# A state-space mixer and feed-forward layer on eight cores: the decay mask built from broadcast cumulative sums

## What was changed

The negated cumulative sum is spilled in f32, 128 columns per head and chunk. For each unit one DMA brings the 1024 values of its 8 heads to all 128 partitions, and the column value of s comes with the tables of the group. VectorE takes max(-L_t, -L_s) in place over 1024 columns, and ScalarE computes exp(-max + (-L_s)), with the second term as its per-partition bias, in eight operations of 128 columns. The two mask matmuls, their loads, the zero fill of their spilled operand and the split into bf16 parts are gone.

```diff
-    mv_sp = dint("mv_sp", NCH * 2 * 64, 1152, BF16)
-    st_sp = dint("st_sp", NCH * 2 * 64, 128, BF16)
-    tab_sp = dint("tab_sp", 4 * 128, 8 * GW, F32)
+    nl_sp = dint("nl_sp", NCH, 64 * 128, F32)
+    tab_sp = dint("tab_sp", 5 * 128, 8 * GW, F32)
...
-    mv = [bfv(O_MV + 2048 * i, 1024) for i in range(2)]
-    st = [bfv(O_ST + 256 * i, 128) for i in range(2)]
-    mvz = bfv(O_HBC, 2048)
+    nl = [f32v(o, 1024) for o in (O_MV, O_DM)]
+    O_NLC = [O_XT2 + 2560 + 512 * i for i in range(2)]
+    nlc = [f32v(o, GW) for o in O_NLC]
+
+    def nl_rows(k):
+
+        return f32v(O_HL + k % 2 * 2048, 512, 64 * (k // 2), 64)
...
-    VA = Steps(sem("v_a"), "min0 min1 scg scm0 scm1")
+    PA = Steps(sem("p_a"), "sc")
+    VA = Steps(sem("v_a"), "clip scg scm0 scm1")
...
-                for q, t in enumerate((t_dtp, t_eL, t_eS, t_s1)):
+                for q, t in enumerate((t_dtp, t_eL, t_eS, t_s1, t_L)):
...
-            elif kind == "mvz":
-                e.wait_ge(g_mv, 1)
-                for k in range(9):
-                    e.dma_start(bass.AP(mv_sp, k * 2048, [[18432, 128], [1, 2048]]), mvz).then_inc(d_mvw, 16)
             elif kind == "mvw":
-                e.wait_ge(d_mvw, 16 * 9)
                 e.wait_ge(v_hl, NCH // 4)
-                for lo in range(2):
-                    src = bass.AP(ar16, lo * 64 * 2 * ARENA_F32 + O_HL // 2,
-                                  [[2 * ARENA_F32, 64], [128, NCH], [1, 128]])
-                    e.dma_start(bass.AP(mv_sp, lo * 64 * 1152, [[1152, 64], [2 * 64 * 1152, NCH], [1, 128]]),
-                                src).then_inc(d_mvw, 16)
-                    e.dma_start(bass.AP(st_sp, lo * 64 * 128, [[128, 64], [2 * 64 * 128, NCH], [1, 128]]),
-                                src).then_inc(d_mvw, 16)
+                for h in range(2):
+                    src = bass.AP(ar32, h * 64 * ARENA_F32 + O_HL // 4, [[ARENA_F32, 64], [128, NCH // 2], [1, 128]])
+                    e.dma_start(bass.AP(nl_sp, h * NCH // 2 * 8192, [[128, 64], [8192, NCH // 2], [1, 128]]),
+                                src).then_inc(d_nlw, 16)
             elif kind == "mv":
                 u, = n
                 if u == 0:
-                    e.wait_ge(d_mvw, 16 * 13)
-                if u < 2:
-                    e.wait_ge(d_mvc, 16 * 4)
-                else:
-                    e.wait_ge(PA.sem, PA.at(u - 2, "m1"))
+                    e.wait_ge(d_nlw, 16 * 2)
+                    e.wait_ge(d_tst, 16 * 5)
+                if u >= 2:
+                    e.wait_ge(AA.sem, AA.at(u - 2, "e1"))
                 g, c = u // NCH, u % NCH
-                e.dma_start(mv[u % 2][0:16, :], bass.AP(mv_sp, c * 147456 + g * 9216, [[73728, 2], [1024, 8], [1, 1024]])
-                            ).then_inc(d_mv[u % 2], 16)
-                e.dma_start(st[u % 2][16:32, :], bass.AP(st_sp, c * 16384 + g * 1024, [[8192, 2], [128, 8], [1, 128]])
-                            ).then_inc(d_mv[u % 2], 16)
+                e.dma_start(nl[u % 2], bass.AP(nl_sp, c * 8192 + g * 1024, [[0, 128], [1, 1024]])).then_inc(
+                    d_nl[u % 2], 16)
...
+                e.dma_start(nlc[g % 2], bass.AP(tab_sp, 4 * 128 * 8 * GW + g * GW, [[8 * GW, 128], [1, GW]])).then_inc(
+                    d_tab[g % 2], 16)
...
-                e.wait_ge(d_mv[u % 2], 32 * (u // 2 + 1))
-                for jb in range(2):
-                    if u > 0:
-                        e.wait_ge(VA.sem, VA.at(u - 1, f"min{jb}"))
-                    e.matmul((PSC, PSD)[jb][0:128, 0:512], st[u % 2], mv[u % 2][:, jb * 512:(jb + 1) * 512],
-                             start=True, stop=True).then_inc(PA.sem, 1)
...
-                for jb in range(2):
-                    e.wait_ge(VA.sem, VA.at(u, f"min{jb}"))
-                    if u > 0:
-                        e.wait_ge(VA.sem, VA.at(u - 1, f"scm{jb}"))
-                    e.activation(m_w[jb], dm_w[jb], AF.Exp).then_inc(AA.sem, 1)
+                e.wait_ge(VA.sem, VA.at(u, "clip"))
+                for j in range(8):
+                    if u > 0 and j % 4 == 0:
+                        e.wait_ge(VA.sem, VA.at(u - 1, f"scm{j // 4}"))
+                    col = u % NCH * 8 + j
+                    ex = e.activation(m_w[j // 4][:, j % 4 * 128:(j % 4 + 1) * 128], nl[u % 2][:, j * 128:(j + 1) * 128],
+                                      AF.Exp, scale=-1.0, bias=nlc[u // NCH % 2][:, col:col + 1])
+                    if j % 4 == 3:
+                        ex.then_inc(AA.sem, 1)
...
+                e.wait_ge(VB.sem, VB.at(0, "d"))
+                e.tensor_scalar(t_L, t_L, -1.0, None, ALU.mult).then_inc(VB.sem, 1)
...
-                v_seq.inc(e.tensor_copy(bfv(O_HL + k * 1024, 512), PSF[:, 0:512]))
-                e.wait_ge(v_seq.sem, v_seq.n)
-                e.tensor_tensor(bfv(O_HL + k * 1024, 512, 64, 64), PSF[64:128, 0:512],
-                                bfv(O_HL + k * 1024, 512, 64, 64), ALU.subtract).then_inc(v_hl, 1)
+                e.tensor_scalar(nl_rows(k), PSF[64 * (k // 2):64 * (k // 2) + 64, 0:512], -1.0, None,
+                                ALU.mult).then_inc(v_hl, 1)
...
-                for jb in range(2):
-                    e.wait_ge(PA.sem, PA.at(u, f"m{jb}"))
-                    if u > 0:
-                        e.wait_ge(AA.sem, AA.at(u - 1, f"e{jb}"))
-                    e.tensor_scalar(dm_w[jb], (PSC, PSD)[jb][:, 0:512], 0.0, None, ALU.min).then_inc(VA.sem, 1)
+                    e.wait_ge(d_tst, 16 * 5)
+                g, c = u // NCH, u % NCH
+                if c == 0:
+                    e.wait_ge(d_tab[g % 2], 32 * (g // 2 + 1))
+                e.wait_ge(d_nl[u % 2], 16 * (u // 2 + 1))
+                e.tensor_tensor(f32ap((O_MV, O_DM)[u % 2], [[128, 8], [1, 128]]),
+                                f32ap((O_MV, O_DM)[u % 2], [[128, 8], [1, 128]]),
+                                f32ap(O_NLC[g % 2] + c * 32, [[1, 8], [0, 128]]), ALU.max).then_inc(VA.sem, 1)
...
-                    if c == 0:
-                        e.wait_ge(d_tab[g % 2], 16 * (g // 2 + 1))
...
-                e.memset(f32v(O_HBC, 1024), 0.0).then_inc(g_mv, 1)
-                for i in range(2):
-                    e.memset(f32v(O_MV + 2048 * i, 512), 0.0).then_inc(g_mv, 1)
-                for i in range(2):
-                    e.memset(f32v(O_ST + 256 * i, 64), 0.0).then_inc(g_mv, 1)
```

More of the change, by code:

```diff
@@ L97, in build_mamba @@
     cst_in = din("cst_in", 128, 512)
-    mv_in = din("mv_in", 32, 1152)
     hbc_sp = dint("hbc_sp", CONV, L, BF16)
-    mv_sp = dint("mv_sp", NCH * 2 * 64, 1152, BF16)
-    st_sp = dint("st_sp", NCH * 2 * 64, 128, BF16)
-    tab_sp = dint("tab_sp", 4 * 128, 8 * GW, F32)
+    nl_sp = dint("nl_sp", NCH, 64 * 128, F32)
+    tab_sp = dint("tab_sp", 5 * 128, 8 * GW, F32)
     gate_sp = dint("gate_sp", II, L, BF16)
@@ L206, in build_mamba @@
     yxd = [f32v(O_YXD + 2048 * i, 512) for i in range(2)]
-    dm_w = [f32v(O_DM + 2048 * i, 512) for i in range(2)]
     m_w = [bfv(O_MW + 1024 * i, 512) for i in range(2)]
@@ L258, in build_mamba @@
     d_wdt, d_tst = sem("d_wdt"), sem("d_tst")
-    d_mvw, d_mvc = sem("d_mvw"), sem("d_mvc")
-    d_mv = [sem(f"d_mv{i}") for i in range(2)]
-    g_mv = sem("g_mv")
+    d_nlw = sem("d_nlw")
+    d_nl = [sem(f"d_nl{i}") for i in range(2)]
     d_wx = [sem(f"d_wx{i}") for i in range(3)]
@@ L285, in build_mamba @@
     p_dt, a_dt = sem("p_dt"), sem("a_dt")
-    VB = Steps(sem("v_tab"), "x one dtp a L S d ca")
+    VB = Steps(sem("v_tab"), "x one dtp a L S d nl ca")
     AB = Steps(sem("a_tab"), "abs exp ln eL eS ed")
@@ L292, in build_mamba @@
     d_tr = [sem(f"d_tr{i}") for i in range(2)]
-    PA = Steps(sem("p_a"), "sc m0 m1")
-    VA = Steps(sem("v_a"), "min0 min1 scg scm0 scm1")
+    PA = Steps(sem("p_a"), "sc")
+    VA = Steps(sem("v_a"), "clip scg scm0 scm1")
     AA = Steps(sem("a_a"), "e0 e1")
@@ L387, in build_mamba @@
     steps += [(t_first + 7.3 + k, 1, ("tr", k)) for k in range(5)]
-    steps += [(t_tab - 2, 1, ("mvz",)), (t_tab + 23.5, 1, ("mvw",)), (t_tab + 26.5, 1, ("mv", 0)), (t_tab + 26.6, 1, ("mv", 1))]
+    steps += [(t_tab + 23.5, 1, ("mvw",)), (t_tab + 26.5, 1, ("mv", 0)), (t_tab + 26.6, 1, ("mv", 1))]
     for u, t in enumerate(t_unit):
@@ L602, in sync_prog @@
                 if g == 0:
-                    e.wait_ge(d_tst, 64)
+                    e.wait_ge(d_tst, 16 * 5)
                 elif g >= 2:
@@ L763, in pe_prog @@
                     e.wait_ge(VB.sem, VB.at(0, "S"))
-                    e.wait_ge(g_mv, 5)
-                    e.wait_ge(d_mvc, 16 * 4)
                 e.wait_ge(a_conv, 6 * (kb + 1))
@@ L1253, in pool_prog @@
                 e.memset(epsc, 1e-5).then_inc(g_cst, 1)
-                e.memset(f32v(O_HBC, 1024), 0.0).then_inc(g_mv, 1)
-                for i in range(2):
-                    e.memset(f32v(O_MV + 2048 * i, 512), 0.0).then_inc(g_mv, 1)
-                for i in range(2):
-                    e.memset(f32v(O_ST + 256 * i, 64), 0.0).then_inc(g_mv, 1)
```

(2 more changed lines are left out.)

## The program it belongs to

```python
# per core: x [2048, 4096]; H = 64 heads of P = 64, N = 128 states, G = 8 groups, K = 4
proj = x @ in_proj_w.T                      # 4096 gate, 6144 hbc, 64 dt
xBC  = silu(causal_conv4(hbc))              # x, B, C
dt_p = softplus(dt + dt_bias); A = -exp(A_log)
state = state * exp(dt_p * A) + dt_p * x (outer) B_t      # for each token
y     = state @ C_t + x * D
yn    = groupnorm(y) * norm_weight * silu(gate)
x = layernorm(x + yn @ out_proj_w.T)
x = layernorm(x + (x @ W_up.T + lora delta of the top-1 expert))
```

## The kernel as it stood

| what | us |
|---|---|
| time, median of 3 runs (lowest to highest) | 4361.95 (4350.35 to 4368.15) |
| the profiled execution's own time | 4346.53 |
| its span (slowest core; fastest core) | 4345.0 (4320.7) |
| PE, PEld busy | 4225.4, 1948.4 |
| DVE, ACT, POOL busy | 2095.3, 1408.3, 1637.5 |

### Profiler output for the unedited kernel

One profiled execution on the slowest core, in us unless ns is written; L12 is line 12 of the kernel. 1 busy time (PEld: TensorE's weight loads), 2 busy tenths in 40 slices (PEclk: granted clock), 3 DMA queues, 4 the chain that ended last, 5 costly groups with the idle time before them and its releaser, 6 DMA issues.

```text
span 4345.0 us, 69585 instructions; the slowest of 8 cores (4320.7 to 4345.0 us)
## 1 busy us (share of the span) xinstructions
PE 4225.4 (97%) x21344; PEld 1948.4 (45%) x21344; DVE 2095.3 (48%) x3480; ACT 1408.3 (32%) x2461; POOL 1637.5 (38%) x1665
## 2 busy tenths in 40 slices
PE   6999999999999999999999799999999999999996
PEld 3544444444444444444444344444444444444442
DVE  0256666666656666666663443323332333233344
ACT  0044555555555555454553111112111111110000
POOL 1034444444444444344433211124441444234455
PEclk9999999999999999999999999999999999999998
DMA  9766656666666666666636778759895888579885
GB/s 162 161 112 125 126 116 127 125 118 128 124 120 126 120 123 126 119 128 118 124 84 132 196 187 206 202 164 245 236 245 167 226 239 233 183 229 262 243 270 198
DMA packets 488630, 725.03 MB, mean 167 GB/s; under 512 B 201576, under 2 KB 320488, under 8 KB 466728
## 3 DMA queue, kind: packets, MB, share of 16 engines
q1 hardware_dynamic: 365224, 262.14, 26.0%
q0 software_dynamic: 33040, 177.64, 25.5%
q10 hardware_dynamic: 90000, 280.80, 19.5%
HBM read 667.85 MB, written 251.13 MB: 212 GB/s over the span
## 4 chain that ended last, share of the span: by engine, by line
PE 90%; DMA 7%; DVE 1%; POOL 1%; issue 1%; SPq 0%; ACT 0%; ACTq 0%; DVEq 0%; POOLq 0%
PE PS L730 50%; PE PS L816 35%; DMA out_fm<-AR 2%; DMA AR<-z_sp 2%; PE PS L775 1%; DMA AR<-wo_bf 1%; DMA AR<-xt 1%; PE PS L789 1%; PE PS L796 1%; PE PS L783 1%; DMA AR<-wu_bf 1%; PE PS L811 1%; DVE AR L1221 0%; POOL AR L1376 0%; PE PS L839 0%
## 5 line engine op out<-in xcount | busy, mean ns | idle before, releaser
L730 PE MATMUL PS<-AR 128*128 128x512 bf16 x10240 | 2258.3, 380 | 22.6 <-DMA AR<-xt 20.9
L816 PE MATMUL PS<-AR 128*128 128x512 bf16 x8192 | 1798.7, 380 | 26.9 <-DMA AR<-wo_bf 26.8
L730 PEld LDWEIGHTS PS<-AR 128*128 128x128 bf16 x10240 | 1002.5, 98 | 1218.0 <-issue 30.2
L816 PEld LDWEIGHTS PS<-AR 128*128 128x128 bf16 x8192 | 802.5, 98 | 1000.6 <-issue 44.0
L1371 POOL TENSOR_TENSOR AR<-AR 128x512 f32<-128x512 f32 x248 | 354.8, 1431 | 1025.8 <-ACT AR L967 1023.0
L1084 DVE SCALAR_TENSOR_TENSOR AR<-AR 128x256 f32<-128x256 bf16 x1152 | 560.1, 495 | 164.6 <-ACT AR L861 80.8
L1172 DVE TENSOR_TENSOR AR<-PS,AR 128x512 f32<-128x512 f32 x256 | 176.8, 691 | 926.6 <-PE PS L816 926.3
L967 ACT ACTIVATE AR<-AR 128x512 f32<-128x512 f32 x256 | 161.2, 630 | 1116.6 <-DVE AR L1172 932.3
L1341 POOL TENSOR_TENSOR AR<-AR 128x512 f32<-128x512 f32 x128 | 161.5, 1262 | 954.9 <-DVE AR L1127 954.9
L1022 DVE CAST AR<-PS 128x512 bf16<-128x512 f32 x320 | 219.5, 686 | 397.6 <-PE PS L730 397.2
L1376 POOL TENSOR_TENSOR AR<-AR 128x512 f32<-128x512 f32 x224 | 301.1, 1351 | 108.8 <-DVE AR L1194 106.0
(11 more groups left out here) (110 smaller groups left out, 2213.8 us busy)
## 6 DMA issues: line engine op xcount, KB each, us to landing
AR<-win_t POOLq DMA_DIRECT2D x160, 512.0 KB, 7.8
AR<-wu_bf ACTq DMA_DIRECT2D x72, 1024.0 KB, 9.3
AR<-wo_bf ACTq DMA_DIRECT2D x64, 1024.0 KB, 8.3
wo_bf<-wout_t POOLq DMA_DIRECT2D x64, 512.0 KB, 7.4
wu_bf<-wup_t POOLq DMA_DIRECT2D x64, 512.0 KB, 7.6
r_sp<-AR ACTq DMA_DIRECT2D x128, 256.0 KB, 5.9
AR<-r_sp SPq DMA_DIRECT2D x128, 256.0 KB, 7.8
h1f_sp<-AR ACTq DMA_DIRECT2D x128, 256.0 KB, 6.8
```

Source lines behind the costliest of these rows:

```text
L730: mm = e.matmul(ps[0:128, 0:TT], wcols(i, dc), xsl(it, dc), start=(dc == 0), stop=(dc == 31))
L816: mm = e.matmul(ps[0:128, 0:TT], w2(tile_of[G], dc), ysl(tt, dc), start=(dc == 0 and mat == 0), stop=(dc == 31))
```

## A guess before measuring

The prediction took TensorE to bound the projection and scan stage: 4362 us minus 56 us for the removed mask matmuls is about 4306, plus a few microseconds of new waits. It predicted 4310 us, range 4290 to 4356.

## Measured

Change in run time: +0.64%.

The changed kernel is slower: the ratio to the kernel before is 1.0064, with a 95% interval of 1.0040 to 1.0087, some 28 us on 4362. The forecast was 4310 us.

What follows compares the result with a forecast made beforehand.

Steps and rivals of the forecast that it cites:

- TensorE sets the end of the stage: In the projection and scan stage TensorE, busy every microsecond from 300 to 2300 us, sets the end.
- its 256 mask matmuls are worth 56 us: Two 128x512 mask matmuls per unit leave TensorE in that stage; 256 at 0.22 us each give 56 us.
- The costs on ScalarE and VectorE: Per unit ScalarE's exponentials take 2.45 us for 1.25; VectorE's maximum of 1.5 to 1.9 us replaces two minima of 0.69.
- Neither comes near the 16 us: ScalarE, about 60% busy afterwards, and VectorE with its maximum both stay well below the 16 us of a unit.
- I allow a few microseconds for new waits: New waits add only a few microseconds to the sum of about 4306 us; the forecast is 4310 us.
- Some ten points of share: At queue q10's rate the broadcast's 67 MB take 4.7% of the span, some ten points in a stage at 0.53 to 0.67.
- The way named for the other side: Slow 4 KB reads delay loads, transposes and VectorE's maximum; TensorE waits 1 us per unit, 4434 us; slower by over 0.5%: 0.12.

## Review

### Why the prediction was wrong

**That TensorE sets the end of the stage, and that its 256 mask matmuls are worth 56 us: right.** With nothing but those matmuls taken out of the kernel before, it ran at 0.9863 of its time, 60 us less.

**The costs on ScalarE and VectorE: sized right, judged wrong.** The forecast had 2.45 us of exponentials per unit and 1.5 to 1.9 us for the maximum; the trace has 2.43 and 1.74. The step that failed is the next one, "Neither comes near the 16 us". It held busy time per engine against the length of a unit. The engines do not run side by side here: each unit goes from VectorE to GpSimd, ScalarE and VectorE again, in fixed orders that also hold the convolution's taps and the normalisation of the unit before, and TensorE waits at the mask multiply. That ring took 14.40 us at its shortest before and takes 15.40 in the changed kernel. TensorE's work for a unit without mask matmuls is 15.83 us on the mean, but 14.5 us in every third or fourth unit, less than the ring. Before, 5.1 us lay between the mask multiply and its use in the median; afterwards 0.8. In the changed kernel TensorE is idle 52 us between 300 and 2200 us on the mean core, and a granted clock below 1.00 behind its stalls takes 10.5 us more, where the kernel before has 2.5 and 0.

**"I allow a few microseconds for new waits": mis-sized.** Against the kernel before without mask matmuls, the stage of the changed kernel ends 73 us later (2444.6 against 2371.6 us, mean of the cores). Taken off one after the other, 31.0 us of it go with the broadcast and 21.7 us with the six extra exponentials; 20.3 us stay. The matmuls gave back 51 of the 73, and the rest is the slowdown. 58 of the 73 us are idle time and clock between 300 and 2200 us. The order matters: with the broadcast still there, two wide exponentials in place of the eight gave 12.4 us. The parts come from one execution of each kernel and are good to some microseconds.

**"Some ten points of share" for the broadcast: mis-sized.** The same 512 KB per unit were costed at the rate of another queue, which in the forecast's row moves 280.8 MB in 19.5% of the DMA engines' span. Between 300 and 2200 us the share rose from 0.70 to 0.88 on the mean of the cores, 18 points, and from 0.65 to 0.93 on core 0; with the broadcast left out of the changed kernel it is 0.74, so some 14 points are the broadcast's. Where the broadcast had a queue of its own it ran at 169 to 256 GB/s at full share, by core, where the queue used for the forecast comes to 331 over the whole kernel. That queue moves nothing between 300 and 2200 us, so its rate is from another stage.

**The way named for the other side, late loads and transposes and an idle TensorE: half right.** The transposes were late, 108 us of GpSimd's waiting on the mean core for 60 before, and landed 6.7 us after issue for 4.3. But VectorE never stood at the maximum for its broadcast, and TensorE was idle 0.45 us per unit and not 1. Lateness alone is not the mechanism either. With the broadcast's traffic added to the kernel before, GpSimd waited 167 us and TensorE stood only 9.7; that kernel came out at 1.0069, 18 us more in the stage, where the same traffic costs 31 in the changed kernel. The traffic costs something anywhere, and more where the ring has no slack to take it up.

**Not in the forecast at all: VectorE and GpSimd disturb one another.** The old minimum read a matmul bank; the new maximum reads two operands from the on-chip arena. GpSimd's cast that starts beside it takes 1596 ns for 604, the operations behind the cast come 1.0 us later, and VectorE's mask multiply, which runs into them, went from a mean of 738 to 867 ns. With both the broadcast and the six extra exponentials out, the kernel is still at 0.9929 and not 0.9863: the mask multiply then starts as early as in the kernel before, takes 2.4 us for 1.4 and ends as late as in the changed kernel, and the ring stays at 15.4 us in most of its short units. In the changed kernel the few units whose cast was short (29 of 860) are no faster, 15.41 us at their shortest. So the exponentials and the disturbance each reach that length, and taking away one leaves the other. That the disturbance makes up the rest is argued from the lengths and their order; no run isolated it.

**The main cause.** The saving on TensorE was real and was given back as idle time of TensorE, because the change made a ring through VectorE, GpSimd and ScalarE 1.0 us longer (15.40 us for 14.40, against TensorE's 15.83 on the mean and 14.5 in its short units) and put 67 MB of traffic beside the transposes that feed it. With the broadcast out, the kernel ran at 0.9949; with the narrow exponentials out, at 1.0009; with both out, at 0.9929; as changed, at 1.0064. That the length of the ring counts, a further run shows from the other side: with the broadcast issued by ScalarE, which added a wait of 0.6 us per unit to the ring (16.02 us) and left the transposes nearly as they were, the time rose to 1.0137.

**The slowest core.** The metric takes the worst of eight. The change spread the cores: 4312.5 to 4410.6 us, where they lay within 24 us of one another. The mean core lost 17 us, the slowest 66 in the profiled execution. With the broadcast out they lay 40 us apart (4301.0 to 4341.3). The profiled execution of the changed kernel is a wide one: averaged over the executions behind the ratios the cores lie 60 us apart in the changed kernel and 30 to 34 in the kernel before.

### What to carry to other kernels

Before moving work off a saturated engine, follow one unit of the work round all engines in the timeline, add up the ring with everything that stands in front of each step in its engine's order, and compare that with the saturated engine's time per unit after the change, the shortest unit as well as the mean. Busy shares of 50 to 65% say nothing about it. Look also at which engines will read the same memory at the same time: an unchanged operation can become longer (here 604 to 1596 ns). If the slack is under the sum of what is added, the saving comes back as waits, and added traffic costs more than it would with slack (here 31 us of the stage for 18).

### What the runs showed of the hardware

- A DMA that repeats one 4 KB row of off-chip memory to 128 partitions ran, with the stage's other traffic beside it, at 169 to 256 GB/s at full share of the engines, by core. The queue of weights and activations comes to 331 GB/s over the whole kernel, but in other stages, so how much of the difference is the repeated row's is not shown.
- VectorE's max over 1024 f32 columns took 1448 ns in the median, 4170 ns beside three operations of GpSimd that followed one another and kept their 1.04 us, and 5530 ns at worst; GpSimd's 512-column cast 604 ns alone and 1596 ns beside the max. VectorE's bf16 multiply of 512 columns took 2.13 us beside two such operations, for 0.43 us alone.
- After stalls of a few microseconds TensorE's granted clock fell to the lower level, 1.2 GHz (weight loads 0.43 us apart for 0.21, a stretch of 10 us at 0.83), in a stage where it had been 1.00 throughout before. On core 0 that cost 18 us on top of 93 us of idle time.
- An exponential of 128 columns with a per-partition bias took 2.43 us for eight in a row, 0.30 us each.
